# Cross attention regrouped around a PSUM scan result, with a new loading order at the start and a shared expert sum at the end

**Trace summary.** How to read it: one execution, slowest core, us unless ns; L and a number is a source line. 1 busy time by engine, 2 the same in 40 slices (tenths; PEclk the granted TensorE clock), 3 DMA queues, 4 the chain that set the end, 5 groups by cost and what they waited for, 6 DMA issues and landing times.

```text
span 120.0 us, 1864 instructions; the slowest of 8 cores (119.1 to 120.0 us)
## 1 busy us (share of the span) xinstructions
PE 108.1 (90%) x526; PEld 72.1 (60%) x526; DVE 106.2 (89%) x192; ACT 88.8 (74%) x229; POOL 80.8 (67%) x94
## 2 busy tenths in 40 slices
PE   6999999999996999789999989999989989599940
PEld 6944444754462844433558767788866777488720
DVE  1477999959999999999999998998999999999981
ACT  4103849999999699999999999969996753644500
POOL 7201697697969589979999599429885847232830
PEclk9999999999999999999999999999999999999999
DMA  3998999999995532000000140000000000000002
GB/s 67 226 245 265 262 334 305 337 326 300 320 333 195 175 79 98 0 0 0 0 0 5 25 150 3 0 0 0 5 0 3 0 0 0 0 5 0 0 0 87
DMA packets 5289, 12.45 MB, mean 104 GB/s; under 512 B 1184, under 2 KB 2464, under 8 KB 4896
## 3 DMA queue, kind: packets, MB, share of 16 engines
q1 hardware_dynamic: 4992, 12.21, 33.7%
q10 hardware_dynamic: 288, 0.14, 0.5%
HBM read 12.08 MB, written 0.26 MB: 103 GB/s over the span
## 4 chain that ended last, share of the span: by engine, by line
DVE 41%; PE 19%; ACT 17%; issue 11%; POOL 5%; DMA 4%; POOLq 1%; DVEq 0%; ACTq 0%
DVE bank L1148 11%; PE bank L892 7%; PE bank L874 5%; ACT x L596 5%; DMA wk<-w_kvr 4%; PE bank L876 4%; ACT x L584 4%; DVE ekv L1183 3%; DVE ekv L1166 3%; POOL rstd L376 3%; ACT x L605 2%; DVE bank L1177 2%; DVE xsb L1148 2%; DVE ekv L1214 2%; DVE xek L1257 2%
## 5 line engine op out<-in xcount | busy, mean ns | idle before, releaser
L874 PE MATMUL bank<-x,wk 128*128 128x512 f32 x48 | 25.1, 603 | 0.1
L876 PE MATMUL bank<-mixed,wk 128*128 128x512 f32 x48 | 24.5, 592 | 0.0
L979 PE MATMUL bank<-x_turned,gu 128*128 128x256 f32 x80 | 18.9, 382 | 1.2 <-DVE gated L1272 1.2
L979 PEld LDWEIGHTS bank<-x_turned,gu 128*128 128x128 f32 x80 | 14.9, 191 | 3.5 <-DVE gated L1272 1.7
L892 PE MATMUL bank<-wo,ekv 128*128 128x256 f32 x64 | 15.1, 386 | 1.4 <-ACT bank L643 1.2
L876 PEld LDWEIGHTS bank<-mixed,wk 128*128 128x128 f32 x48 | 9.1, 189 | 11.6 <-issue 10.6
L892 PEld LDWEIGHTS bank<-wo,ekv 128*128 128x128 f32 x64 | 11.7, 189 | 5.7 <-ACT bank L643 3.1
L874 PEld LDWEIGHTS bank<-x,wk 128*128 128x128 f32 x48 | 8.8, 194 | 9.0 <-issue 7.7
L420 POOL TENSOR_TENSOR hidden<-gated,half_up 128x256 f32<-128x256 f32 x10 | 6.8, 686 | 7.3 <-DVE gated L1272 4.2
L1148 DVE TENSOR_TENSOR_SCAN bank<-bank,ek 128x512 f32<-128x512 f32 x8 | 9.8, 1227 | 1.6 <-ACT ek L536 1.2
L353 POOL TENSOR_TENSOR mixed<-mixed,x 128x512 f32<-128x512 f32 x9 | 10.0, 1125 | 1.9 <-ACT mixed L556 1.9
(11 more groups left out here) (155 smaller groups left out, 257.2 us busy)
## 6 DMA issues: line engine op xcount, KB each, us to landing
x<-x_turned SPq DMA_DIRECT2D x11, 256.0 KB, 8.0
gu<-gate_up SPq DMA_DIRECT2D x1, 2560.0 KB, 15.5
rows<-x_rows SPq DMA_DIRECT2D x4, 512.0 KB, 7.5
ctx<-ctx_turned SPq DMA_DIRECT2D x4, 512.0 KB, 6.9
dn<-down SPq DMA_DIRECT2D x1, 1280.0 KB, 18.3
wk<-w_kvr SPq DMA_DIRECT2D x5, 128.0 KB, 5.9
wo<-w_o SPq DMA_DIRECT2D x1, 256.0 KB, 6.8
out<-total SPq DMA_DIRECT2D x2, 128.0 KB, 1.7
```

What stands on the lines that cost most here:

```text
L874: pe.matmul(bank[:, :], wk[:, m, j, 1, :], x_in(b, 2), start=True, stop=False)
L876: pe.matmul(bank[:, :], wk[:, m, j, 0, :], mixed[:, b % PARITY, m, :], start=False, stop=True)\
L979: last = pe.matmul(kvr_banks[u % 2][:, g * OWN:(g + 1) * OWN], gu[:, k, u, g, :], x2_turned[:, k, :], start=g == 0 and k == 0, stop=k == J ...
```

**Timings so far.**

- median of 3 runs: 121.86 us (121.82 to 132.62)
- profiled execution: 121.76 us, span of its slowest core 120.0 us
- TensorE busy: 108.1 us (90%)
- VectorE busy: 106.2 us (89%)
- ScalarE busy: 88.8 us (74%)
- GpSimd busy: 80.8 us (67%)
- chain that ended last: VectorE 41%, TensorE 19%, ScalarE 17%, issue 11%, GpSimd 5%
- granted TensorE clock, 8 cores: 0.990 to 0.999 of full speed

**Task.**

```
x = norm(x + attn(x))            # k, v, r = mixed x @ W; decaying scans a, b over T = 512
                                 # sigmoid(r) * (a + exp(u+k) v) / (b + exp(u+k)) @ Wo
x = norm(x + cross(x, ctx))      # below, k = x, v = ctx
x = norm(x + ffn(x))             # shared expert, 8 experts, top 2, mean weight per expert

# cross, per channel, step t:
out = A + exp(u + k) * (v * Bm + max(t - 1, 0))
A   = exp(-w) * A + [t > 0] * exp(k) * v
Bm  = exp(w) * Bm + [t > 0] * exp(-k)
```

**Patch.** The cross output was `E (V B + time) + x1` and is computed as `(E V) B + E time + x1`, where `E V` is the product that the decaying scan needs anyway. `growing_scan` now writes `scan_bank`, and VectorE multiplies it by `E V` there. The SBUF tile of that scan and its memsets are gone. The table that shares the products and all the engines' lists are new. The first projection starts with the mixed channels, its weights are loaded by SyncE as the second transfer instead of by ScalarE, and VectorE subtracts before it makes the mix factors. In the expert sum VectorE's accumulators lie in PSUM, and experts 6 and 7 are weighted and added by GpSimd; ScalarE makes all eight diagonals.

```diff
         ON_VECTOR = {
-            "check": ((0, 1),),
-            "estimate": ((0, 1), (3, 0), (3, 1)),
-            "in": ((2, 0), (2, 1), (3, 1)),
-            "value": ((0, 1), (1, 1), (2, 0), (2, 1), (3, 0), (3, 1)),
-            "timed": ((0, 0), (2, 0), (2, 1), (3, 0), (3, 1)),
-            "boost": ((0, 1), (3, 1)),
+            "check": ((0, 1), (1, 1), (3, 1)),
+            "estimate": ((0, 1), (3, 0)),
+            "in": ((3, 0), (3, 1)),
+            "timed": ((3, 1),),
+            "boost": ((1, 0), (3, 1)),
         }
...
-            for i in (0, 2):
-                sync.dma_start(x_in(0, i), x_turned[0, :, i * T:(i + 1) * T]).then_inc(in_x[0][i], 16)
+            sync.dma_start(x_in(0, 0), x_turned[0, :, 0:T]).then_inc(in_x[0][0], 16)
+            load_w(0, 0)
+            sync.dma_start(x_in(0, 2), x_turned[0, :, 2 * T:3 * T]).then_inc(in_x[0][2], 16)
...
             def growing_scan(b, j):
                 dve.wait_ge(xenk_done, at(b, j))
                 p = b % PARITY
-                scan(xsb[:, p, j, 2:T], xeg, xenk[:, p, j, 1:T - 1], j).then_inc(xsb_done, 1)
+                scan_bank_free()
+                scan(scan_bank[:, 2:T], xeg, xenk[:, p, j, 1:T - 1], j).then_inc(xsb_done, 1)
...
+            def cross_grown(b, j):
+                p = b % PARITY
+                dve.wait_ge(*product_at("in", b, j))
                 dve.wait_ge(xsb_done, at(b, j))
-                V.tensor_tensor(xenk[:, p, j, :], xsb[:, p, j, :], ctx[:, p, j, :], ALU.mult).then_inc(dve_vb, 1)
+                V.tensor_tensor(xenk[:, p, j, 2:T], xekv[:, p, j, 2:T], scan_bank[:, 2:T], ALU.mult).then_inc(dve_vb, 1)
+                scan_reader[:] = dve_vb, at(b, j)
 
             def cross_timed(b, j):
                 p = b % PARITY
-                dve.wait_ge(*product_at("value", b, j))
-                V.tensor_tensor(xenk[:, p, j, :], xenk[:, p, j, :], tm[:, :], ALU.add).then_inc(dve_timed, 1)
+                dve.wait_ge(*product_at("in", b, j))
+                V.tensor_tensor(xek[:, p, j, :], xek[:, p, j, :], tm[:, :], ALU.mult).then_inc(dve_timed, 1)
 
             def cross_boost(b, j):
                 p = b % PARITY
-                dve.wait_ge(*product_at("timed", b, j))
-                dve.wait_ge(*product_at("in", b, j))
-                V.tensor_tensor(xek[:, p, j, :], xek[:, p, j, :], xenk[:, p, j, :], ALU.mult).then_inc(dve_y, 1)
+                dve.wait_ge(dve_vb, at(b, j))
+                dve.wait_ge(*sum_at(b, j))
+                V.tensor_tensor(xek[:, p, j, 2:T], xenk[:, p, j, 2:T], xek[:, p, j, 2:T], ALU.add).then_inc(dve_joined, 1)
 
             def cross_sum(b, j):
                 dve.wait_ge(xsa_done, at(b, j))
-                dve.wait_ge(*sum_at(b, j))
+                dve.wait_ge(*product_at("boost", b, j))
...
             def shared_and_residual():
                 dve.wait_ge(y_ready, SU)
-                V.tensor_tensor(total[:, :, :], kvr_banks[2][:, :].rearrange("p (t c) -> p t c", t=OT),
-                                x2_rows[:, :, :], ALU.add).then_inc(combined, 1)
+                V.tensor_tensor(even, kvr_banks[2][:, 0:C], x2_rows[:, 0, :], ALU.add)
+                V.tensor_tensor(total[:, 1, :], kvr_banks[2][:, C:2 * C], x2_rows[:, 1, :], ALU.add).then_inc(combined, 1)
...
+                V.scalar_tensor_tensor(even, y_tile(0, 0), factor[:, 0, 0:1], even, ALU.mult, ALU.add)\
+                    .then_inc(combined, 1)
+                V.tensor_scalar(odd, y_tile(1, 0), factor[:, 0, 1:2], None, ALU.mult).then_inc(odd_done, 1)
+                for e in range(2, E - 2):
+                    sums, done, before = (odd, odd_done, e // 2) if e % 2 else (even, combined, 1 + e // 2)
+                    dve.wait_ge(done, before)
+                    V.scalar_tensor_tensor(odd_sum[:, :] if e == E - 3 else sums, y_tile(e, 0), factor[:, 0, e:e + 1], sums,
+                                           ALU.mult, ALU.add)\
+                        .then_inc(done, 1)
+                dve.wait_ge(pool_shares, 2)
+                dve.wait_ge(combined, E // 2)
+                V.tensor_tensor(even, even, hidden[:, 0, :], ALU.add).then_inc(combined, 1)
+                dve.wait_ge(odd_done, E // 2 - 1)
                 dve.wait_ge(combined, 1 + E // 2)
-                V.tensor_tensor(total[:, 0, :], total[:, 0, :], odd[:, :], ALU.add).then_inc(combined, 1)
+                V.tensor_tensor(even, even, odd_sum[:, :], ALU.add).then_inc(combined, 1)
```

More of the change, by code:

```diff
@@ L69, in build @@
         x1 = sb("x1", [P, PARITY, NT, C])
-        xek, xekv, xsb = [skewed(n, SKEW, PARITY, JT, T) for n in ("xek", "xekv", "xsb")]
+        xek, xekv = [skewed(n, SKEW, PARITY, JT, T) for n in ("xek", "xekv")]
         xenk = sb("xenk", [P, PARITY, JT, T])
@@ L149, in build @@
         pool_s, r2_done, sq_done = sem("pool_s"), sem("r2_done"), sem("sq_done")
-        pool_xekv, pool_vb, pool_timed, pool_y = [sem(n) for n in ("pool_xekv", "pool_vb", "pool_timed", "pool_y")]
-        dve_xekv, dve_vb, dve_timed, dve_y = [sem(n) for n in ("dve_xekv", "dve_vb", "dve_timed", "dve_y")]
+        pool_xekv, pool_timed = sem("pool_xekv"), sem("pool_timed")
+        dve_xekv, dve_timed, dve_vb, pool_joined, dve_joined = [sem(n) for n in (
+            "dve_xekv", "dve_timed", "dve_vb", "pool_joined", "dve_joined")]
         routed, sums_copied, sums_turned, sums_kept = [sem(n) for n in (
@@ L249, in build @@
             "in": (pool_xekv, dve_xekv),
-            "value": (pool_vb, dve_vb),
             "timed": (pool_timed, dve_timed),
-            "boost": (pool_y, dve_y),
+            "boost": (pool_joined, dve_joined),
         }
@@ L385, in cross_in, with cross_residual @@
                 pool.tensor_tensor(xekv[:, p, j, :], xek[:, p, j, :], ctx[:, p, j, :], ALU.mult).then_inc(pool_xekv, 1)
[L387 to L392, removed]
             def cross_timed(b, j):
                 p = b % PARITY
-                pool.wait_ge(*product_at("value", b, j))
-                pool.tensor_tensor(xenk[:, p, j, :], xenk[:, p, j, :], tm[:, :], ALU.add).then_inc(pool_timed, 1)
+                pool.wait_ge(*product_at("in", b, j))
+                pool.tensor_tensor(xek[:, p, j, :], xek[:, p, j, :], tm[:, :], ALU.mult).then_inc(pool_timed, 1)
+            def cross_residual(b, j):
+                p = b % PARITY
+                pool.wait_ge(*product_at("timed", b, j))
+                pool.wait_ge(x1_copied, at(b, j))
+                pool.tensor_tensor(xek[:, p, j, :], xek[:, p, j, :], x1_turned[:, p, j, :], ALU.add).then_inc(pool_s, 1)
             def cross_boost(b, j):
                 p = b % PARITY
[L403 to L412, removed]
+                pool.wait_ge(dve_vb, at(b, j))
+                pool.wait_ge(*sum_at(b, j))
+                pool.tensor_tensor(xek[:, p, j, 2:T], xenk[:, p, j, 2:T], xek[:, p, j, 2:T], ALU.add).then_inc(pool_joined, 1)
             def hide(u):
@@ L438, in _ @@
             check(0, 0)
+            estimate(0, 0)
             mix(1, 0)
-            estimate(0, 0)
+            mix(1, 2)
             newton(0, 0)
-            mix(1, 2)
             part(2)
@@ L451, in _ @@
             estimate(1, 0)
-            mix(3, 0)
-            check(1, 1)
-            estimate(1, 1)
             newton(1, 0)
             cross_in(0, 0)
-            cross_value(0, 0)
+            estimate(1, 1)
+            cross_timed(0, 0)
             cross_in(0, 1)
-            cross_boost(0, 0)
             cross_residual(0, 0)
             cross_timed(0, 1)
+            cross_residual(0, 1)
+            cross_boost(0, 0)
+            cross_boost(0, 1)
             scale_and_shift(1)
-            cross_residual(0, 1)
+            mix(3, 0)
             mix(3, 2)
             mix(3, 1)
+            estimate(2, 0)
             check(2, 0)
@@ L468, in _ @@
             cross_in(1, 1)
-            estimate(2, 0)
             own_scale_and_shift()
-            cross_value(1, 0)
+            cross_timed(1, 0)
             newton(2, 0)
+            cross_timed(1, 1)
             estimate(2, 1)
             check(2, 1)
-            cross_timed(1, 0)
-            cross_boost(1, 0)
+            check(3, 0)
             cross_residual(1, 0)
-            check(3, 0)
-            cross_timed(1, 1)
+            cross_residual(1, 1)
             scale_and_shift(2)
-            cross_boost(1, 1)
@@ L482, in _ @@
[L482 to L486, removed]
+            hide(0)
+            estimate(3, 1)
+            newton(3, 0)
+            hide(1)
+            cross_in(2, 0)
+            cross_in(2, 1)
+            cross_timed(2, 0)
+            cross_boost(1, 1)
+            cross_residual(2, 0)
+            cross_boost(2, 0)
+            cross_timed(2, 1)
             hide(2)
-            cross_boost(2, 0)
+            scale_and_shift(3)
@@ L489, in _ @@
+            cross_residual(2, 1)
+            cross_boost(2, 1)
             hide(3)
[L490 to L493, removed]
             hide(4)
+            cross_timed(3, 0)
```

(169 more changed lines are left out.)

121 lines of the change are left out of this document (49 added, 72 removed).

**Outcome.** New time over old: 0.9864, so faster.

The changed kernel takes 120.22 us (median of 4 runs, 120.06 to 120.41) against 121.84 us: ratio 0.9864, 95% interval 0.9851 to 0.9878, 1.62 us less. In the profiled executions the spans of its cores (first to last instruction) are 117.8 to 118.4 us, those of before 119.1 to 120.0 us. Beside it stands the span of the kernel before from the same session of measurements.

What follows compares the result with a forecast made beforehand. VectorE was taken to bound the kernel where most of the change acts. The terms -1.7 + 0.15 - 0.4 - 0.3 sum to -2.3 us, some of it coming back as new waits: 119.7 us, range 118.2 to 121.2.

Steps and rivals of the forecast that it cites:

- within 2%: Whole kernel: the outcome class of a time within 2% of before, chance 0.54; faster by over 2% had 0.42, slower 0.04.
- That VectorE bounds the kernel: Where most of the change acts: VectorE, busy 106.2 of 120.0 us, has little idle time from first scan to expert sum.
- The products of the cross attention: Cross attention, VectorE: twelve operations leave and ten come, at about 0.7 us each; row by row some 1.7 us less.
- all scans now share one bank: Scans in program order on one PSUM bank: some of the gain comes back as new waits, no separate size given.
- The shared sum in two steps: Shared sum: splitting it gives back about 0.15 us.
- The expert sum: End of the kernel: eight of nine VectorE steps of 0.43 us remain, GpSimd's pair should be in time; minus 0.4 us.
- The start: First projection: earlier weights and subtraction take 0.3 us off the first exponential; turning the two matmuls around gains nothing alone.
- New waits for GpSimd: Cross attention: some of the gain comes back because VectorE's last cross sums wait for GpSimd; no separate size given.
- the last cross sums wait for GpSimd's join: End of the cross attention: VectorE's last sums wait for a GpSimd join, giving back some gain, not sized separately.
- The other side: Middle of the kernel: GpSimd falls behind and holds up joins and products VectorE needs in order, ending near 122.5 us.
- four waits of about 1 us: Middle of the kernel: VectorE's waits if GpSimd falls behind, said to end the kernel near 122.5 us.

**Why the prediction was right, and which of its steps were not.**

The forecast was 119.7 us (118.2 to 121.2) with "within 2%" as likeliest, from a sum of 2.3 us less than before; the kernel took 120.22 us, 1.62 us less. It was right that VectorE's list sets the time and that the cross attention has most of the gain. It was wrong on the start, and what it added up for the cross attention came near for reasons that in part cancel.

**The main cause.** The kernel is faster because VectorE's list is shorter: by 1.3 us between its first scan and the factors of the experts (101.27 to 99.94 us, medians of eight cores), and by 0.5 us in the expert sum (3.88 to 3.35 us). The cross attention with its new lists, put alone into the kernel before, took 1.20 us off the cores' spans, of 1.50 us that the whole change took off. That part depends on the place of one operand. With the growing scan's result in PSUM, the eight products that read it have one SBUF tensor, and GpSimd's steps don't hold them up (673 to 686 ns each). With nothing changed but that result back in SBUF, they took up to 1572 ns, VectorE's steps were stretched by 3.8 us in all (1.4 us before the change, none on seven of eight cores after it), and spans were 121.90 us, 2.0 us worse than before the change.

**That VectorE bounds the kernel: right.** With two more 128x512 products, which take 1.2 us of VectorE's list, the spans were 1.0 us longer (0.50 us shorter than before instead of 1.50).

**The products of the cross attention, put at 1.7 us less: too large, and incomplete.** The step took twelve products away and added ten, each at its busy time of about 0.7 us. In the list a product whose neighbours are independent takes 0.60 us, and the products together went from 13.08 to 11.96 us: 1.12 us less, of which about 0.5 us is that GpSimd no longer stretches some of them. Against it stood a cost that the forecast named and did not price: all scans now share one bank. A scan that ends in it is followed by the step that reads it, and the next scan must wait for that reader. The growing scans took 0.87 us more of the list and the quotients 0.58 us more, though their records hardly grew (1204 to 1223 ns for a growing scan, 687 to 689 for a quotient); the forecast left at most 0.1 us for all new waits (2.3 us off 121.86, and 119.7 given). On its side stood something that it left out: four unchanged Newton products lost 0.77 us, since the one that a GpSimd step had held up now starts 0.12 us ahead of one, and idle time fell by 0.57 us. The cost of 1.45 us and the gain of 1.34 us nearly cancel, which is luck; the part came to 1.2 us.

**The shared sum in two steps, put at 0.15 us more: right in sign, about 0.07 us in the list.**

**The expert sum, put at 0.4 us less: right.** With the old sum put back alone the spans were 0.35 to 0.55 us longer. One step less and the sums in PSUM gave 0.33 us up to the first statistics (3.68 to 3.35 us) and 0.14 us behind them; the other 0.2 us of the 3.88 us were gone with the new lists already.

**The start, put at 0.3 us less: wrong.** The step was that earlier weights and an earlier subtraction bring the first exponential forward, while turning the first two matmuls around costs nothing. The mixes did start 0.35 us earlier (6.00 to 5.65 us, medians of eight cores). But turned around, the first matmuls wait for the mix: they start at 6.55 us, where the matmuls on `x` started at 6.39 us before, and the first scan starts at 9.25 us against 9.18 us. The changed kernel with the old start had spans of 118.15 us against 118.10. What the weights and the subtraction would gain with the old order of the matmuls, no run shows. The first scan's start differs between cores by more than 1 us (7.96 to 9.56 us in the kernel before), so two pages of different cores seemed to show 0.6 us that isn't there.

**New waits for GpSimd, "the last cross sums wait for GpSimd's join": there is one of 0.2 us, at 87 us, and the kernel before had one like it, at 48 us.** What came back came as dependence between VectorE's own steps, through the shared bank. The other side, GpSimd falling behind, stayed out, though it is busy for 2.0 us more. Its price was also added up wrongly: four waits of about 1 us on top of 119.7 us would end near 123.7 us, not 122.5.

What stays open: how the 1.2 us of the cross attention divides between the new formula and the new order of the lists. No run had one without the other; the runs show only that in the new order the formula pays if its operand lies in PSUM. Part of the gain, the Newton product's 0.9 us, hangs on which engine starts first by 0.03 or 0.12 us, which the lists decide.

**What to carry to other kernels.**

Where VectorE and GpSimd both work on SBUF most of the time, look at VectorE's steps with two SBUF tensors: let a scan or a matmul leave one of them in PSUM, and GpSimd doesn't hold the step up (683 to 685 ns on average in both kinds here). The count of such steps alone tells little: 24 of them were stretched by 1.4 us in all before the change, and 22 by 3.8 us in the changed kernel with the scan's result back in SBUF. Price a step by its place in the queue (start to next start), not by its record: independent 0.60 us, with a dependent one behind it about 0.8 us, and blocked up to 1.5 us for the same product. And compare the same core, or the median of all, before reading a difference of half a microsecond between two pages.

**What was not expected of the hardware.**

- One operand of eight products, moved from PSUM to SBUF at equal size and order, cost 3.5 to 3.8 us of 118: 0.69 us at most became up to 1.57 us, and a blocked step pushed later ones into further meetings (a timed product from 0.69 to 1.46 us).
- A PSUM operand costs a product nothing in its record: 683 ns against 686 ns with both in SBUF. The Trainium skill, page "VectorE: DVE Perf Modes", section "The TRN2 errata — SBUF-src ops pay a fixed extra latency per instruction", gives (N + 151) / 0.96 ns for an fp32 `tensor_tensor` addition, which is 691 ns at N = 512; the rows have 685 and 686 for products.
- The chain's largest share was ScalarE's (39%), and still 1.0 of 1.2 us added to VectorE (17%) reached the end. How much slack ScalarE had, no run shows.
